# First attention of a two-layer kernel: scores six quarters behind the maxima instead of seven, and half of a copied pair queued behind the second unit's row of maxima

## The chip, the cores and the metric

The kernel runs on 1 core of one Trainium2 chip. The metric is the device time of one execution in microseconds (us), median of several runs. Before the change it is 447.12 us.

## The reference

Two transformer layers run one after the other on 1024 rows (2 batches of 512 tokens, width 256). Only the first part matters here, softmax attention with 16 heads of 16 dimensions; behind it come a mixture-of-experts layer, a linear attention and a second mixture of experts, which the change does not touch.

```python
q = (x @ Wq.T + bq).reshape(B, S, NH, HD).transpose(0, 2, 1, 3)
k = (x @ Wk.T + bk).reshape(B, S, NH, HD).transpose(0, 2, 1, 3)
v = (x @ Wv.T + bv).reshape(B, S, NH, HD).transpose(0, 2, 1, 3)
scores = jnp.einsum('bhqd,bhkd->bhqk', q, k) / np.sqrt(HD).astype(jnp.float32)
probs = jax.nn.softmax(scores, axis=-1)
ctx = jnp.einsum('bhqk,bhkd->bhqd', probs, v)
ctx = ctx.transpose(0, 2, 1, 3).reshape(B, S, NH * HD)
return ctx @ Wo.T + bo
```

## The kernel before

**The exact maximum.** Queries and keys are split into three bf16 parts each, and six products of parts, stacked in 96 rows (`QP`, `KP`), give a score. Softmax needs each query's maximum over the keys first. So every score is computed twice. A "maxima" matmul (line 1570) has queries in the output's partitions; VectorE (DVE) reduces it to one maximum a query (line 1117). The negative maxima of four heads, again as three bf16 parts (lines 1127 to 1130), are turned by TensorE (line 1611, `nm`), copied by ScalarE (ACT) into `NMT` (line 877), and moved by a DMA of SyncE's queue (SP, line 574) into three more rows of `QP`. The "score" matmul (line 1605) has keys in the partitions and reads 99 rows, so its result already has the maximum taken off. ScalarE takes the exponential (line 870), and a third product with the values (line 1624, `pv`) accumulates the context.

**Units and quarters.** A unit is four heads of one batch; there are `UN = 8`. A quarter of a unit is one block of 128 queries (for the maxima) or of 128 keys (for scores and context). A loop over `NQ` quarters is written out on each engine, and `quarter_of(q)` says what stands in quarter q: the maxima of quarter q, the scores of quarter q - `LAG`, the context product one quarter behind the scores, the turning back of a unit's context (`norm`, line 1632, taken up by DVE lines 1141 and 1142) two behind them. The negative maxima of a unit (`negmax`) come in the first quarter behind its four maxima, whatever `LAG` is. `NQ` is 32 + `LAG` + 4. The first seven quarters also hold the rest of the projections (line 1525) and the splitting of their results (ACT lines 840 and 845, DVE lines 1090, GpSimd (POOL) line 698).

**Order on TensorE.** In a quarter with maxima and scores the order is: maxima of head 0, score of head 0, maxima of head 1, score of head 1, and so on. Ahead of the first score of a unit TensorE waits for the DMA of line 574 (`negmax_loaded`). The maxima have three banks of PSUM, the scores three others. In a quarter that has maxima alone and neither values nor a projection, the one with q equal to `LAG` - 1, 14 small matmuls (line 1544, `keep_warm`) stand behind each half.

**Order on SP.** `move_part` moves the parts of one projection into `QP` or `KP`, 16 partitions at a time (line 538); `move_pair(i, hg)` does it for a query and a key projection: 12 DMAs of 64 KB for half of the heads, or of 128 KB for all eight. Pairs 0 and 2 (36 DMAs) belong to the first batch, pairs 4 and 6 to the second, whose maxima begin at quarter 16. Inside the loop, SP waits for `NMT`, issues the row of negative maxima, and then copies: pair 4 whole behind unit 0, pair 6 behind unit 1. From quarter 12 on it also issues pieces of the next layer's weights (line 557) and clears memory (line 560), each quarter's share after that quarter's last score.

```python
if kt == 0:
    pe.wait_ge(negmax_loaded[u], 16)
for h in range(4):
    if h and "max" in w:
        maxima(*w["max"], (h,))
    bank = wait_free(pe, ("s", u, kt, h))
```

Of the kernel before, what the change touches and what calls it, by code (L numbers as in the profile page):

```python
# [47 lines left out]

KR = 6 * HD
UN = 8  # L50
LAG = 7
NPT = 8


# [56 lines left out]
def quarter_of(q):  # L111

    out = {}
    if q < 4 * UN:
        out["max"] = divmod(q, 4)
    if q % 4 == 0 and 0 < q <= 4 * UN:
        out["negmax"] = q // 4 - 1
    if 0 <= q < 2:
        out["v"] = 1, q
    if 2 <= q < 6:  # L120
        out["project"] = q + 2
    if 3 <= q < 7:
        out["split"] = q + 1
    if 0 <= q - LAG < 4 * UN:
        out["score"] = divmod(q - LAG, 4)
    if 0 <= q - LAG - 1 < 4 * UN:
        out["pv"] = divmod(q - LAG - 1, 4)
    if 0 <= q - LAG - 2 < 4 * UN and (q - LAG - 2) % 4 == 3:
        out["norm"] = (q - LAG - 2) // 4
    if 0 <= q - LAG - 3 < 4 * UN and (q - LAG - 3) % 16 == 15:  # L130
        out["ctxT"] = (q - LAG - 3) // 16
    if 0 <= q - LAG - 4 < 4 * UN and (q - LAG - 4) % 16 == 15:
        out["wo"] = (q - LAG - 4) // 16
    return out
# [149 lines left out]
def two_layers(nc, d):  # L284
    uses = plan()
    ctx = ExitStack()
    with ctx:
# [200 lines left out]
        def wait_filled(eng, key):  # L488
            bank, n = uses.at[key]
            eng.wait_ge(filled[bank], n + 1)  # L490
            return bank

        def wait_drained(eng, key):
            bank, n = uses.at[key]
            eng.wait_ge(drained[bank], n + 1)
# [12 lines left out]
        def _(sp):  # L508
# [23 lines left out]
            def move_part(i, k, hg):  # L532
                qk, b, m = proj_key(i)
                heads = HP if m else HP // 2
                first = HP * m + heads * hg
                sp.wait_ge((part1_done, part2_done, part3_done)[k], i + 1)
                for g in groups[qk][k]:
                    sp.dma_start((QP, KP)[qk][b][HD * g:HD * g + HD, first:first + heads, :],  # L538
                                 PC[b][HD * heads * hg:HD * heads * hg + HD * heads, i % 4, S * k:S * k + S])\
                        .then_inc(parts_moved[i][hg], 16)  # L540

            def move_pair(i, hg=0):

                for j, k in ((i, 0), (i + 1, 0), (i, 1), (i, 2), (i + 1, 1), (i + 1, 2)):
                    move_part(j, k, hg)
# [22 lines left out]
            for q in range(NQ):  # L568
                w = quarter_of(q)
                if "negmax" in w:  # L570
                    u = w["negmax"]
                    wait_drained(sp, ("nm", u))
                    b, g = divmod(u, 4)
                    sp.dma_start(QP[b][KR:KR + 3, 4 * g:4 * g + 4, :].rearrange("a h (q t) -> a (h q) t", t=P),
                                 NMT[:, u % 2, :]).then_inc(negmax_loaded[u], 16)
                    if u == 0:
                        move_pair(4, 0)
                        move_pair(4, 1)
                    if u == 1:
                        move_pair(6)  # L580
                if q in paced:
                    wait_filled(sp, ("s", *w["score"], 3))
                    k = paced.index(q)
                    for piece, args in pieces[k * len(pieces) // len(paced):(k + 1) * len(pieces) // len(paced)]:
                        piece(*args)
# [1469 lines left out]
```

## Time and profile before

| what | us |
|---|---|
| median of 3 runs | 447.12 (446.03 to 448.12) |
| the profiled execution | 449.23 |
| its span | 447.5 |
| TensorE busy | 416.0 (93%) |
| VectorE busy | 236.0 (53%) |
| ScalarE busy | 166.7 (37%) |
| GpSimd busy | 88.5 (20%) |

The span runs from the first to the last instruction; 1.7 us of the profiled execution lie around it. The first attention's quarters run from about 23 to 150 us. Averages over the whole span say little of them: TensorE, VectorE and SP's queue each hold them up at some place, and what a change is worth there is read from the order of single instructions. A busy TensorE is not at its peak, because the ends of its matmuls are modelled; the distance between starts is the safer number.

### The profile page before, as it was taken

Reading aid. Unit: us, or ns where it says so; the run is one execution under the profiler, and the core shown is the slowest. Engines: PE = TensorE matmul, PEld = TensorE weight load, DVE = VectorE, ACT = ScalarE, POOL = GpSimd, SP = SyncE. Lnnn points to the kernel's source line nnn. Section 1 sums busy time; section 2 is a strip of 40 time slices with the busy share of each in tenths; the row PEclk is TensorE's granted clock in tenths of the full one; section 3 lists DMA queues with packets and bytes.
Section 4 is the critical chain, followed back from the end, with each engine's and each line's share of the span. In section 5 each row is a group of like instructions: output and inputs, shape, how many; then the busy total and the mean of one; then the engine's idle time right before and its main releaser. Section 6 shows DMA issues by size and latency. Waiting matters only on the chain.

```text
span 447.5 us, 6998 instructions
## 1 busy us (share of the span) xinstructions
PE 416.0 (93%) x2408; PEld 231.0 (52%) x2408; DVE 236.0 (53%) x545; ACT 166.7 (37%) x345; POOL 88.5 (20%) x101
## 2 busy tenths in 40 slices
PE   6988898999899799999999999899989998999993
PEld 5553222233422464566777756575666674354442
DVE  5399987987672247222222215787579542233331
ACT  2603766766479632103434375142202221211110
POOL 3496100000000001750000027830000051111112
PEclk9999999999999999998999999999999899999999
DMA  7249697553144820638997223263000035876530
GB/s 214 70 110 119 115 121 166 162 142 94 59 137 142 296 61 0 200 107 274 295 319 263 72 73 105 70 223 167 0 1 1 1 120 179 268 236 204 158 102 9
DMA packets 37849, 61.05 MB, mean 136 GB/s; under 512 B 5685, under 2 KB 24887, under 8 KB 37688
## 3 DMA queue, kind: packets, MB, share of 16 engines
q1 hardware_dynamic: 35080, 53.25, 42.1%
q0 software_dynamic: 2736, 7.35, 4.8%
q8 instruction: 21, 0.34, 0.3%
q14 instruction: 12, 0.10, 0.1%
HBM read 39.63 MB, written 15.03 MB: 122 GB/s over the span
## 4 chain that ended last, share of the span: by engine, by line
PE 68%; DVE 14%; issue 5%; DMA 5%; POOL 4%; SPq 2%; ACT 1%; POOLq 0%; DVEq 0%; ACTq 0%
PE ps L1509 28%; PE ps L1704 13%; DVE MX L1117 6%; PE ps L1624 5%; PE ps L1605 3%; POOL sorted_x L766 3%; PE ps L1570 3%; PE ps L1753 2%; DMA R<-NMT 2%; PE ps L1525 2%; PE ps L1724 2%; SPq L538 2%; PE ps L1897 2%; PE ps L1495 2%; PE ps L1920 1%
## 5 line engine op out<-in xcount | busy, mean ns | idle before, releaser
L1117 DVE TENSOR_REDUCE MX<-ps 128x1 f32<-128x512 f32 x128 | 79.6, 681 | 8.6 <-PE ps L1570 8.6
L870 ACT ACTIVATE R<-ps 128x512 f32<-128x512 f32 x128 | 66.7, 604 | 26.2 <-PE ps L1605 26.1
L1704 PE MATMUL ps<-R 128*64 (+2 forms) x364 | 63.9, 482 | 2.6 <-DMA R<-in_ffn 1.3
L766 POOL DMA_INDIRECT sorted_x<-rows_all,slot x24 | 23.6, 984 | 195.0 <-DVE slot L1255 129.8
L1307 DVE TENSOR_TENSOR R<-ps,R 128x176 f32<-128x176 f32 (+1 forms) x35 | 16.2, 462 | 77.4 <-ACT R L940 42.7
L1509 PE MATMUL ps<-R 128*128 x184 | 56.1, 430 | 0.7 <-issue 0.7
L1570 PE MATMUL ps<-R 96*128 96x512 bf16 x128 | 47.3, 382 | 4.5 <-DVE MX L1117 2.6
L1605 PE MATMUL ps<-R 99*128 99x512 bf16 x128 | 45.4, 380 | 3.9 <-DMA R<-NMT 2.2
L1704 PEld LDWEIGHTS ps<-R 128*64 128x64 f32 x364 | 27.0, 137 | 36.2 <-issue 29.3
L1509 PE MATMUL ps<-XT,R 128*128 128x512 f32 x88 | 40.5, 616 | 0.0
L1509 PEld LDWEIGHTS ps<-R 128*128 128x128 f32 x184 | 32.2, 194 | 7.6 <-issue 1.6
L1624 PE MATMUL ps<-R 128*32 128x512 f32 x256 | 34.1, 604 | 0.6 <-ACT R L870 0.6
L1570 PEld LDWEIGHTS ps<-R 96*128 96x128 bf16 x128 | 12.3, 97 | 39.3 <-DVE MX L1117 17.2
L940 ACT ACTIVATE R<-ps 128x176 f32<-128x176 f32 (+1 forms) x35 | 14.5, 413 | 48.3 <-PE ps L1704 28.5
L775 POOL DMA_INDIRECT R<-sorted_y,slot x16 | 15.5, 967 | 72.4 <-DMA sorted_y<-R 67.8
L1509 PEld LDWEIGHTS ps<-XT,R 128*128 128x128 f32 x88 | 17.1, 197 | 19.9 <-issue 19.8
L932 ACT ACTIVATE R<-ps 128x256 f32<-128x256 f32 x35 | 12.8, 380 | 38.2 <-PE ps L1724 26.2
L800 POOL DMA_INDIRECT out<-R,target x12 | 11.8, 981 | 60.0 <-DVE target L1314 46.8
L1509 PE MATMUL ps<-W,XT 128*128 128x256 f32 x96 | 22.7, 382 | 0.9 <-DVE rows_all L1043 0.9
L1428 DVE TENSOR_TENSOR R<-ps,R 128x2048 f32<-128x2048 f32 x8 | 18.3, 2285 | 7.9 <-PE ps L1897 7.9
L1605 PEld LDWEIGHTS ps<-R 99*128 99x128 bf16 x128 | 12.1, 98 | 17.9 <-issue 5.7
L1834 PE MATMUL ps<-R 128*128 128x256 f32 x96 | 21.2, 379 | 0.0
(206 smaller groups left out, 538.7 us busy)
## 6 DMA issues: line engine op xcount, KB each, us to landing
R<-in_ffn SPq DMA_DIRECT2D x26, 512.0 KB, 4.8
R<-in_ffn SPq DMA_DIRECT2D x20, 352.0 KB, 3.2
R<-in_gate SPq DMA_DIRECT2D x1, 4096.0 KB, 14.7
sorted_x<-blank SPq DMA_DIRECT2D x6, 514.0 KB, 6.0
R<-sorted_x SPq DMA_DIRECT2D x24, 128.5 KB, 2.8
R<-R SPq DMA_DIRECT2D x48, 64.0 KB, 2.6
R<-R SPq DMA_DIRECT2D x24, 128.0 KB, 6.0
sorted_x<-blank SPq DMA_DIRECT2D x12, 256.0 KB, 2.1
```

The source lines that it names most:

```text
L766: g.indirect_dma_start(sorted_x[n], bass.IndirectOffsetOnAxis(ap=slot[:, k, t:t + 1], axis=0), rows_all[:, t, 0:(H, ROW)[n]], None).then_i ...
L775: g.indirect_dma_start(bufs0[6][:, i, :], None, sorted_y, bass.IndirectOffsetOnAxis(ap=slot[:, k, t:t + 1], axis=0))\
L870: s.activation(PT[:, i % NPT, :], ps[:, bank, :], ACT.Exp, scale=1.0 / HD ** 0.5)\
L1117: v.reduce_max(MX[:, u, h, qt:qt + 1], ps[:, bank, :], AX.X).then_inc(drained[bank], 1)
L1307: v.tensor_tensor(hh[:, j % 2, 0:hw], up, sg[:, j % 2, 0:hw], ALU.mult).then_inc(drained[bank], 1)
L1428: v.tensor_tensor(PD[:, n % 2, :], ps[:, 0:SCORE_BANKS, :].rearrange("p k i -> p (k i)"), DT.rearrange("p h i -> p (h i)"), ALU.mult).then ...
L1509: ins = t_.matmul(out, lhsT, rhs, start=n == 0, stop=n == len(pairs) - 1, **kw)
L1570: t_.matmul(ps[:, bank, :], QP[b][0:KR, 4 * g + h, tok(qt)], KP[b][0:KR, 4 * g + h, :], start=True, stop=True).then_inc(filled[bank], 1)
L1605: t_.matmul(ps[:, bank, :], KP[b][0:KR + 3, 4 * g + h, tok(kt)], QP[b][0:KR + 3, 4 * g + h, :], start=True, stop=True).then_inc(filled[ban ...
L1624: ins = t_.matmul(ps[32 * h:32 * h + 32, 6, :], VA[:, TB * b + kt, col:col + 32], PT[:, (16 * u + 4 * kt + h) % NPT, :], start=kt == 0, st ...
L1704: ins = t_.matmul(out[SUB * c:SUB * c + SUB, :], lhsT[:, P * k + SUB * c:P * k + SUB * c + SUB], ws[c][:, k], start=k == 0, stop=k == w.sh ...
L1834: ins = t_.matmul(ps[:, bank, H * e:H * e + H], HS[:, m, tok(t)], sd0[:, m, :], start=m == 0, stop=m == MS - 1)
```

## The change

`LAG` goes from 7 to 6, and the second half of pair 4's copies moves from behind unit 0's negative maxima to behind unit 1's.

```diff
 UN = 8
-LAG = 7
+LAG = 6
@@
                     if u == 0:
                         move_pair(4, 0)
+                    if u == 1:
                         move_pair(4, 1)
-                    if u == 1:
                         move_pair(6)
```

On TensorE, where the projections end and the first scores begin (quarters 5 and 6). Line 1525 is the second half of the last projection, 1570 are maxima, 1605 scores. Before:

```order
L1525 MATMUL ps<-XT,W 128x512
L1570 MATMUL ps<-R 128x512 x2
L1544 MATMUL ps<-identity_bf 128x128 x14
L1570 MATMUL ps<-R 128x512 x2
L1544 MATMUL ps<-identity_bf 128x128 x14
L1570 MATMUL ps<-R 128x512
L1605 MATMUL ps<-R 128x512
```

Now:

```order
L1525 MATMUL ps<-XT,W 128x512
L1570 MATMUL ps<-R 128x512
L1605 MATMUL ps<-R 128x512
L1570 MATMUL ps<-R 128x512
L1605 MATMUL ps<-R 128x512
```

The first score stands behind one maxima matmul of quarter 6 instead of behind four and one of quarter 7, and the 28 small matmuls are gone, since quarter 5 (now `LAG` - 1) has a projection.

On SP's queue, from the last copies of the first batch (16x8x512) to the row of unit 2. `R<-NMT` are the rows of negative maxima of units 0, 1 and 2; 16x4x512 are the halves of pair 4, the second 16x8x512 is pair 6:

```order
 L538 DMA R<-R 16x8x512 x12
 L574 DMA R<-NMT 3x16x128
-L538 DMA R<-R 16x4x512 x24
+L538 DMA R<-R 16x4x512 x12
 L574 DMA R<-NMT 3x16x128
+L538 DMA R<-R 16x4x512 x12
 L538 DMA R<-R 16x8x512 x12
 L574 DMA R<-NMT 3x16x128
```

Between the rows of units 0 and 1 there are 12 copies instead of 24, and between the rows of units 1 and 2 there are 24 instead of 12. The pieces of weights further on shift by a quarter, by the same rule as before.

On VectorE, from the negative maxima of unit 1 (lines 1127 to 1130) to those of unit 2. Before:

```order
L1130 TENSOR_TENSOR NM<-nres,NM 128x16
L1117 TENSOR_REDUCE MX<-ps 128x1 x16
L1127 TENSOR_SCALAR NM<-MX 128x16
L1128 SCALAR_TENSOR_TENSOR nres<-MX,NM 128x16
L1129 CAST NM<-nres 128x16
L1130 TENSOR_TENSOR NM<-nres,NM 128x16
L1117 TENSOR_REDUCE MX<-ps 128x1 x4
L1141 RECIPROCAL RD<-ps 128x16
L1142 TENSOR_TENSOR rows_all<-ps,RD 128x4x64
```

Now:

```order
L1130 TENSOR_TENSOR NM<-nres,NM 128x16
L1117 TENSOR_REDUCE MX<-ps 128x1 x16
L1127 TENSOR_SCALAR NM<-MX 128x16
L1128 SCALAR_TENSOR_TENSOR nres<-MX,NM 128x16
L1129 CAST NM<-nres 128x16
L1130 TENSOR_TENSOR NM<-nres,NM 128x16
L1141 RECIPROCAL RD<-ps 128x16
L1142 TENSOR_TENSOR rows_all<-ps,RD 128x4x64
```

A unit's context is taken up directly behind the negative maxima of a later unit, and no longer one quarter of maxima behind them.

## Rows read from the trace of the kernel before

**Rows 1.** Chain that ended last, 56 to 73 us: start us, us, what

```profile
56.10 2.23 DMA R<-NMT
58.38 0.39 PE ps L1605
...
65.02 7.10 DMA R<-NMT
72.16 0.39 PE ps L1605
```

**Rows 2.** Timeline of TensorE, 41 to 46 us: start, duration, what, idle time before it

```profile
41.05 0.60 PE L1570 MATMUL ps<-R 96*128 96x512 bf16 x2
...
45.58 0.38 PE L1605 MATMUL ps<-R 99*128 99x512 bf16 x1 [1.17 <-issue]
```

**Rows 3.** Timeline of SP's queue, 38 to 64 us

```profile
38.73 0.89 SPq L574 DMA_DIRECT2D R<-NMT  x1
39.67 16.38 SPq L538 DMA_DIRECT2D R<-R  x24
56.10 0.75 SPq L574 DMA_DIRECT2D R<-NMT  x1
56.89 8.08 SPq L538 DMA_DIRECT2D R<-R  x12
```

**Rows 4.** Line 538 alone: the copy issued at 36.8 us

```profile
DMA to landing us min/median/max: 8.9/8.9/8.9
```

**Rows 5.** Line 538 alone: the copy issued at 64.4 us

```profile
DMA to landing us min/median/max: 7.6/7.6/7.6
```

**Rows 6.** Timeline of VectorE, 44 to 49 us

```profile
44.67 0.74 DVE L1090 SCALAR_TENSOR_TENSOR R<-ps,bias_col,R 128x512 f32<-128x512 f32 x1
45.33 0.68 DVE L1117 TENSOR_REDUCE MX<-ps 128x1 f32<-128x512 f32 x1
46.21 1.89 DVE L1117 TENSOR_REDUCE MX<-ps 128x1 f32<-128x512 f32 x3 [0.20 <-PE ps L1570]
48.13 0.17 DVE L1127 TENSOR_SCALAR NM<-MX 128x16 bf16<-128x16 f32 x1
```

**Rows 7.** Timeline of ScalarE at 50 us: the copy of unit 1's negative maxima

```profile
50.73 0.26 ACT L877 ACTIVATE NMT<-ps 48x128 bf16<-48x128 bf16 x1
```

**Rows 8.** Timeline of TensorE, one unit from quarter 20 on

```profile
87.18 0.39 PE L1570 MATMUL ps<-R 96*128 96x512 bf16 x1
...
89.27 0.24 PE L1611 MATMUL ps<-identity_bf,NM 128*48 128x128 bf16 x1
...
96.88 0.39 PE L1570 MATMUL ps<-R 96*128 96x512 bf16 x1
...
99.73 0.39 PE L1570 MATMUL ps<-R 96*128 96x512 bf16 x1
```

**Rows 9.** Timeline of TensorE at the end of the maxima

```profile
131.70 0.82 PE L1605 MATMUL ps<-R 99*128 99x512 bf16 x3
...
137.98 1.06 PE L1624 MATMUL ps<-R 128*32 128x512 f32 x8
...
139.95 1.06 PE L1624 MATMUL ps<-R 128*32 128x512 f32 x8
```

**Rows 10.** Timeline of SP's queue at unit 4's row

```profile
90.16 0.72 SPq L574 DMA_DIRECT2D R<-NMT  x1
```

**Rows 11.** Windows: us, TensorE busy (x), its weight loads, DVE, ACT, POOL, granted clock, DMA share, GB/s

```profile
202.00:204.00 2.00, 1.33 (x5) 0.86 (x6) 0.00 (x0) 0.44 (x2) 0.00 (x0) 0.91 0.77 161
204.00:206.00 2.00, 2.00 (x6) 1.13 (x6) 0.34 (x1) 0.70 (x2) 0.00 (x0) 0.50 0.99 371
206.00:208.00 2.00, 2.00 (x9) 1.32 (x8) 0.03 (x1) 0.33 (x2) 0.00 (x0) 0.74 1.00 288
...
444.00:446.00 2.00, 0.00 (x0) 0.00 (x0) 0.00 (x0) 0.00 (x0) 0.00 (x0) 1.00 0.00 0
446.00:448.00 2.00, 0.00 (x0) 0.00 (x0) 0.00 (x0) 0.00 (x0) 0.00 (x0) 0.50 0.00 0
```

## Prediction

> **What bounds the kernel now.** I read four views in this order: the chain that ended last, SP's timeline, TensorE's timeline from the first score to the end of the maxima, and the windows with the granted clock.
>
> The chain [rows 1] shows that two rows of negative maxima, and not TensorE, set the time between 56 and 72 us. Unit 1's row is issued at 56.10 and its first score starts at 58.38. Unit 2's is issued at 65.02 and waits 7.10 us to land; the score starts at 72.16. SP's timeline says why [rows 3]. It takes 0.67 us to issue a copy (8.13 us for 12, from 56.89 [rows 3] to 65.02 [rows 1]), whether it moves 64 or 128 KB. The small copies land at about that pace; the large ones don't. The last of them, issued at 64.36, lands 7.6 us later, at 72.0 [rows 5], and the row issued behind it lands 0.1 us later [rows 1]. The same holds at the start: the last large copy of the first batch is issued at 36.80 and lands 8.9 us later, at 45.7 [rows 4]; the row of unit 0 stands behind it at 38.73 [rows 3], and the first score starts at 45.58 [rows 2]. So a row on SP's queue lands with the copies ahead of it. Alone it takes 2.23 us [rows 1].
>
> Behind 72 us TensorE sets the pace. A quarter with maxima, scores and context takes 2.85 us (96.88 to 99.73), a unit 12.55 us (87.18 to 99.73) [rows 8], of which 4 x 2.85 are the quarters. Behind the maxima a quarter without them takes 1.97 us (137.98 to 139.95) [rows 9].
>
> **The change, part by part.** I follow one time, the start of unit 2's first score, and then what is left behind it.
>
> *First score.* It stands where it stood, at 45.58: its row is behind the same copies [rows 3, 4]. What changes is what TensorE has done by then. It has issued one of quarter 6's maxima (at 41.05 [rows 2]) instead of all four and one of quarter 7. The other three are queued behind the waiting score, and behind them on VectorE stand the remainder of the last projection and the maxima of quarter 7. VectorE reduces three maxima from 46.21 to 48.10, and before it goes on at once to unit 1's negative maxima at 48.13 [rows 6]. Now it still owes there one remainder (0.66, as from 44.67 to 45.33 [rows 6]) and four maxima at 0.6 each (1.89 for three [rows 6], 2.4 together): unit 1's negative maxima come 3.07 us later. They were copied by ScalarE at 50.73 to 50.99 [rows 7] and then lay waiting for SP until 56.10. Now they are copied at 54.06, and SP, with 12 copies less ahead of them, is free by 47.4 (39.67 plus 12 at 0.64), so the row is issued at 54.06.
>
> *Unit 1.* The row is there at 54.06 + 2.23 = 56.3. TensorE wants it at 57.4: its turning matmul stands 0.9 us ahead of the copy (the like pair is 89.27 and 90.16 [rows 8, 10]), at 53.2, and then come one context product (1.0), one quarter (2.85) and one maxima matmul. No wait; unit 1 starts 1.0 us earlier than at 58.38. This is the gain that the reordering has.
>
> *Unit 2.* SP now issues 24 copies behind that row instead of 12. The row of unit 2 was to land 16.06 us after unit 1's issue (56.10 to 72.16 [rows 1]). The 12 more small copies add one issue block of 8.13 us [rows 1, 3]; their data move inside it. 54.06 + 16.06 + 8.13 = 78.25. TensorE would be there 12.4 us after unit 1's start at 57.4 (four quarters of 2.85, and 1.0 for the turning matmuls and a pause for VectorE), at 69.8, and waits 8.4 us, with VectorE idle behind it. Against 72.16 that is **6.1 us later**. From below: if the small copies were issued at 0.64 and the large ones landed as before, 77.6. From above: the large copies of the first batch took 16.0 us from the first issue (11 times 0.64 ahead of 36.80, so 29.7) to the last landing (36.80 + 8.9 [rows 4]), these 15.1, so 79.2.
>
> *What is left then.* From unit 2's first score to the end of the maxima there were 17 quarters, now there are 18: **2.85 us more** [rows 8]. Behind the maxima there are 6 quarters instead of 7: **1.97 us less** [rows 9]. A unit's other 1.15 us (12.55 less 11.4 [rows 8]) are turning matmuls and two short pauses for VectorE. The taking up of a context moves next to the negative maxima on VectorE, which joins two pauses of TensorE of some 0.25 us into one of 0.4; I put 0.1 a unit at nothing. The rows of units 3 to 7 now have 1.0 + 2.85 + 0.2 + 0.2 = 4.2 us from the turning matmul to the first score; they need 0.9 + 2.23 = 3.1 [rows 1, 8, 10]. Hidden, with 1.1 us left. Unit 7 has no maxima beside it and so only 3.2 us; at most 0.4 us there.
>
> *The clock.* TensorE idles from 41.4 to 45.6 without the 28 small matmuls, and from about 70 to 78.2. In the windows from 202 to 208 us the granted clock goes to 0.50, the lower level of 1.2 GHz, and the three windows together lose 0.18 + 1.00 + 0.52 = 1.7 us of full speed [rows 11]. After the last matmul it is still 1.00 in the window 444 to 446 and 0.50 in the next [rows 11], so an idle time of some 4 us does not always bring it down there and 8 us will. For the second wait I take one such loss, **1.7 us**, all on the path, since TensorE is the bound there; ends 0.8 and 2.6 (half and one and a half times). For the first, the half-speed matmuls feed VectorE more slowly and put off unit 1's row and all behind it: I take **0.9 us**, ends 0 and 1.7.
>
> The Trainium skill, "TensorE: Matmul & The Clock Gate", Part 1, says that the idle array falls back to half its clock and that activity has to release it again; the trace agrees, with 0.50 in the window behind the last matmuls and the full clock while the engine is busy.
>
> Sum: 6.1 + 2.85 - 1.97 + 1.7 + 0.9 = **9.6 us**. The profiled execution of 449.2 would become 458.8; the median of 447.1, made of runs from 446.0 to 448.1, 456.7. All that follows the attention hangs on its end, so nothing behind takes the delay up.
>
> **The rivals.**
> 1. *The clock falls only at the second wait, or at neither.* For it: 1.17 us of idle [rows 2] and the first 4 us after the last matmul [rows 11] passed without a fall. Then 455.8 or 454.1. What decides is whether it is down when the quarters go on at 46 and at 78 us.
> 2. *The moved copies cost no time* (the other side: not slower). If the 12 small copies went out in the shadow of the large ones, unit 2's row would land at 54.06 + 16.06 = 70.1, TensorE would wait 0.3 us and start unit 2 2.0 us early: 447.1 - 2.0 + 2.85 - 1.97 gives **446.0** (446.9 with the first fall of the clock). It decides at 69.8: any landing before that is free. Against it: SP issues one copy after the other, 12 in 8.13 us [rows 1, 3], and 24 don't fit between 54.8 and 69.
> 3. *The row passes the copies' data.* Issued at 71.0 and landing 2.2 us later, at 73.2, it would let unit 2 start 1.2 us late: 447.1 + 1.2 + 2.85 - 1.97 + 0.9 = **450.1**. Against it: both rows behind large copies waited for them [rows 1, 4, 5].
> 4. *The shorter way from maxima to scores costs a wait in each unit.* The 1.1 us left go if the row lands behind a piece of weights; a wait of 0.6 us in five units gives 3 us more, **459.7**. Against it: such a piece is issued several us ahead of the row.
> 5. *The change does little*, because the quarters behind the wait run closer together than 2.85 us. I find no row for it.
>
> The Trainium skill, "DMA: Bandwidth & Descriptors", "Queues, rings and completion order", says that completion isn't first in, first out for one issuing engine; that alone would favour rival 3. It also says that on each DMA engine the descriptors are taken in the order of the ring, which speaks for the forecast, and the trace agrees with that: a row landed 7.10 us after its issue, 0.1 us behind the last copy.
>
> **How the numbers follow.** Forecast as summed, 0.50; rival 1, 0.33; rival 2, 0.04; rival 3, 0.03; rival 4, 0.06; rival 5, 0.04. The time is that of the forecast, **456.7 us**. The range goes from 453.0 (rival 1 without any fall, and the lower end of unit 2's landing) to 460.0 (rival 4, or both upper ends of the clock). Within 0.5%, about what a measurement of this kernel can tell from no change, are 444.9 to 449.4: the chance of faster by more is 0.02, of within 0.06 (rival 2 ends there, and half of rival 5), of slower 0.92. Some 0.89 of the chance lies in cases inside the range, less what their sizes may be off.
>
> **What would show it right or wrong.** In the profile of the changed kernel: the first score still at 45.6; unit 1's row issued at about 54 (55 with the clock down) and no wait at its first score; 24 copies behind it; a wait of 7 to 9 us ahead of unit 2's first score, ended by the row's DMA, at 78 to 79; a granted clock under 1 behind it; the maxima ending at 141 to 143 instead of 131.7; six quarters of scores alone. Wrong would be a row of unit 2 that lands before 77 us, an issue of unit 1's row long before 54, or a first score that moves.

## The result, and the profile after

| | before | after |
|---|---|---|
| median, us | 447.62 (4 runs, 446.03 to 448.32) | 459.94 (4 runs, 458.44 to 460.81) |
| the profiled execution | 449.23 | 460.81 |
| its span | 447.5 | 459.1 |

The ratio is 1.0295, with a 95% interval from 1.0253 to 1.0337: slower by 12 to 13 us. (The ratio is an estimate of its own and not the quotient of the two medians, which is 1.0275.) All medians and ratios in this document are of executions in the faster of the two states that the chip shows. The forecast was slower by 9.6 us, 456.7 in a range of 453.0 to 460.0. The measured median is just inside the range, but the measured ratio on the 447.1 of the forecast is 460.3, just above it. The direction, the place and the mechanism came as written; the size did not: the landing of unit 2's row and both losses of the clock were put too small.

The chain that ended last shows the new wait (start us, us, what). It answers to [rows 1]:

```profile
73.19 0.61 SPq L538
73.84 7.93 DMA R<-NMT
...
81.83 0.61 PE ps L1605
```

Unit 2's row is issued at 73.84, after an unbroken string of copies, and lands 7.9 us later. Its first score starts at 81.83, where it was 72.16. SP's timeline answers to [rows 3]:

```profile
39.60 0.89 SPq L574 DMA_DIRECT2D R<-NMT  x1
40.54 8.14 SPq L538 DMA_DIRECT2D R<-R  x12
56.42 0.75 SPq L574 DMA_DIRECT2D R<-NMT  x1
57.22 16.58 SPq L538 DMA_DIRECT2D R<-R  x24
73.84 0.75 SPq L574 DMA_DIRECT2D R<-NMT  x1
```

From 48.7 to 56.4 SP issues nothing: it waits for unit 1's negative maxima, which are not there, while 12 copies stand behind them that could have gone out (in experiment 1, with the same lag, they are issued in this time). TensorE's timeline answers to [rows 2]. Its first part is the first score, its second part unit 2's:

```profile
41.93 0.38 PE L1570 MATMUL ps<-R 96*128 96x512 bf16 x1
46.35 0.58 PE L1605 MATMUL ps<-R 99*128 99x512 bf16 x1 [4.04 <-issue]
...
51.85 0.57 PE L1570 MATMUL ps<-R 96*128 96x512 bf16 x1
52.25 0.38 PE L1605 MATMUL ps<-R 99*128 99x512 bf16 x1
...
71.84 0.39 PE L1570 MATMUL ps<-R 96*128 96x512 bf16 x1
81.83 0.61 PE L1605 MATMUL ps<-R 99*128 99x512 bf16 x1 [9.59 <-DMA R<-NMT]
...
86.61 0.39 PE L1570 MATMUL ps<-R 96*128 96x512 bf16 x1
```

A matmul of 512 columns is 0.6 us long where it is 0.38 elsewhere: from 46.35 to 52 and again from 81.83 to 86. The windows (columns as in [rows 11]) say why:

```profile
42.00:44.00 2.00, 0.31 (x2) 0.00 (x0) 1.83 (x3) 0.73 (x2) 0.10 (x2) 1.00 1.14 126
44.00:46.00 2.00, 0.00 (x0) 0.00 (x0) 0.00 (x0) 0.47 (x1) 1.13 (x1) 0.85 1.20 119
46.00:48.00 2.00, 1.65 (x4) 0.58 (x5) 0.60 (x1) 0.77 (x2) 0.00 (x0) 0.50 1.17 133
48.00:50.00 2.00, 2.00 (x6) 0.73 (x5) 1.68 (x4) 1.49 (x3) 0.00 (x0) 0.50 0.96 135
50.00:52.00 2.00, 2.00 (x6) 0.73 (x5) 1.99 (x4) 1.64 (x4) 0.81 (x1) 0.50 0.06 8
52.00:54.00 2.00, 2.00 (x13) 0.37 (x11) 1.76 (x7) 1.27 (x3) 0.80 (x2) 0.94 0.00 0
...
76.00:78.00 2.00, 0.00 (x0) 0.00 (x0) 0.00 (x0) 0.00 (x0) 0.00 (x0) 0.53 1.15 123
...
84.00:86.00 2.00, 2.00 (x11) 0.29 (x9) 1.13 (x2) 1.19 (x2) 0.00 (x0) 0.50 0.07 7
```

The granted clock falls to its lower level in both idle times and stays there about 5 to 6 us after the work has come back, although the engine is then busy. VectorE's timeline answers to [rows 6]:

```profile
43.15 0.69 DVE L1117 TENSOR_REDUCE MX<-ps 128x1 f32<-128x512 f32 x1
47.40 0.69 DVE L1117 TENSOR_REDUCE MX<-ps 128x1 f32<-128x512 f32 x1 [3.57 <-PE ps L1570]
...
50.37 2.77 DVE L1117 TENSOR_REDUCE MX<-ps 128x1 f32<-128x512 f32 x4
53.18 0.17 DVE L1127 TENSOR_SCALAR NM<-MX 128x16 bf16<-128x16 f32 x1
```

It has one of quarter 6's maxima, waits 3.6 us for the next, and comes to unit 1's negative maxima at 53.2 instead of 48.1.

### The profile page after: what moved, and what is told of

Same layout as the page of the kernel before. It is cut to its first block, busy times and chain, and to the rows that moved or that the text cites. A ratio compares the mean times of both kernels' runs of the same rounds, so it can differ in the third digit from the quotient of the medians.

```text
span 459.1 us, 6942 instructions
## 1 busy us (share of the span) xinstructions
PE 418.3 (91%) x2380; PEld 231.5 (50%) x2380; DVE 236.3 (51%) x545; ACT 167.5 (36%) x345; POOL 88.3 (19%) x101
## 4 chain that ended last, share of the span: by engine, by line
PE 66%; DVE 13%; issue 6%; DMA 5%; SPq 4%; POOL 3%; ACT 2%; POOLq 0%; DVEq 0%; ACTq 0%
PE ps L1509 27%; PE ps L1704 13%; DVE MX L1117 5%; PE ps L1624 4%; PE ps L1570 4%; PE ps L1605 4%; SPq L538 3%; POOL sorted_x L766 3%; PE ps L1525 3%; DMA R<-NMT 2%; PE ps L1753 2%; PE ps L1495 2%; PE ps L1724 2%; PE ps L1897 2%; PE ps L1920 1%
## 5 line engine op out<-in xcount | busy, mean ns | idle before, releaser
L1117 DVE TENSOR_REDUCE MX<-ps 128x1 f32<-128x512 f32 x128 | 80.1, 683 | 24.2 <-PE ps L1570 24.1
L1605 PE MATMUL ps<-R 99*128 99x512 bf16 x128 | 48.6, 402 | 14.3 <-DMA R<-NMT 10.0
L1570 PE MATMUL ps<-R 96*128 96x512 bf16 x128 | 49.9, 401 | 3.1 <-DVE MX L1117 2.3
L932 ACT ACTIVATE R<-ps 128x256 f32<-128x256 f32 x35 | 12.8, 380 | 37.4 <-PE ps L1724 26.2
L800 POOL DMA_INDIRECT out<-R,target x12 | 11.8, 981 | 60.0 <-DVE target L1314 46.2
```

The source lines that it names most:

```text
L1117: v.reduce_max(MX[:, u, h, qt:qt + 1], ps[:, bank, :], AX.X).then_inc(drained[bank], 1)
L1570: t_.matmul(ps[:, bank, :], QP[b][0:KR, 4 * g + h, tok(qt)], KP[b][0:KR, 4 * g + h, :], start=True, stop=True).then_inc(filled[bank], 1)
L1605: t_.matmul(ps[:, bank, :], KP[b][0:KR + 3, 4 * g + h, tok(kt)], QP[b][0:KR + 3, 4 * g + h, :], start=True, stop=True).then_inc(filled[ban ...
```

## Experiments

I call "the first attention" the time from the first maxima matmul to the last turning matmul of a context (line 1632). It is 126.6 us before (23.35 to 149.96) and 138.1 us after (24.21 to 162.31), 11.5 us more. What stands around it is not steady: it takes from 316.5 to 321.0 us in the profiled executions below (320.9 before, 321.0 after), so medians and the first attention don't agree to the microsecond. A part of that goes with the clock: behind the first attention the windows of the profile before lose 5.9 us of full speed, those of the fastest kernel below 1.1. What an edit in the first attention does is therefore read from the first attention, and the medians stand beside it. Each "before" below is that kernel's median in the same comparison.

**1. The two halves of the change, apart.** The lag alone:

```diff
-LAG = 7
+LAG = 6
```

> The lag of six alone; both halves of pair 4 stay behind unit 0's row of negative maxima. Theory (the 12 copies moved between the rows of units 1 and 2, and not the lag, make the large wait): unit 2's first score starts at about 72 to 73 us as in the kernel before, because its row is issued at 65 and lands behind the same copies; one more quarter beside the maxima (2.85) and one less behind them (2.3) leave 448 us, at most 449.5 with the first fall of the clock. Rival (the shorter lag itself costs, since the first score blocks the maxima and VectorE): most of the 12 us stay, 455 us or more.

Measured: 447.99 against 447.56, ratio 1.003 (0.9988 to 1.0071). SP's timeline:

```profile
40.59 15.79 SPq L538 DMA_DIRECT2D R<-R  x24
56.52 0.75 SPq L574 DMA_DIRECT2D R<-NMT  x1
57.31 8.75 SPq L538 DMA_DIRECT2D R<-R  x12
68.81 0.75 SPq L574 DMA_DIRECT2D R<-NMT  x1
```

Unit 2's row is issued when it is ready, at 68.81 and not at 65 as expected, behind copies that have been issued by 66.06, and the first score of the unit starts at 72.40 without a wait. The first score of all still waits (46.30, after 3.94 us), and the first attention takes 126.5 us, as long as before. So the lag with its block at the start costs nothing that shows in the end. The copies alone:

```diff
                     if u == 0:
                         move_pair(4, 0)
+                    if u == 1:
                         move_pair(4, 1)
-                    if u == 1:
                         move_pair(6)
```

> The lag of seven as before; only the second half of pair 4's copies is moved behind unit 1's row. Theory: unit 1's row is issued when it is ready, at 51, and TensorE's wait of 1.0 us there goes; unit 2's row is issued 17.4 us after it, at 68.4, and waits 7.9 us, so unit 2's first score starts at 76.3 instead of 72.2: 451.8 us, and 453.9 if the clock falls in the wait of some 6 us. Rival (the moved copies cost nothing as long as the lag is seven): 446.6.

Measured: 451.74 against 447.56, ratio 1.0105 (1.0042 to 1.0167). The wait list of TensorE between 30 and 165 us (line, waited for, total, times, longest) names it:

```profile
PE ps L1605 <- DMA R<-NMT: 5.3, 1, 5.3
```

Unit 2 starts at 75.91 (expected 76.3), and the granted clock is down from about 73 us on. With the clock down 453.9 was expected, 2.2 us too much: counted from the first maxima matmul (24.34 here, 23.35 before), unit 2 starts only 2.8 us later than before, and what is left behind it takes 1.7 us more. The first attention takes 131.0 us. So the copies cost 4 us at a lag of seven and, since the lag alone costs none, 12 at a lag of six. The two do not add up: the lag makes unit 1's negative maxima late (issued at 56.4 against 51.7 here), and the 24 copies are queued behind them.

**2. The first fall of the clock.** Small matmuls ahead of the first score's wait, in the changed kernel:

```diff
+                    if u == 0 and kt == 0:
+                        keep_warm(("s", 0, 0, 0), 60)
                     if kt == 0:
                         pe.wait_ge(negmax_loaded[u], 16)
```

> The changed kernel with 60 small matmuls ahead of the wait for unit 0's row, which fill the first 4 us of idle time. Theory (the clock at 0.50 from 45 to 52 us put off unit 1's row by 1.6 us, and all behind it): the clock stays at 1.00 there, unit 1's row is issued 8.5 us after the first score instead of 10.1, and the time is 1.6 us shorter, 458.3. Rival (VectorE, not the clock, set when unit 1's row is ready): the row is issued 10.1 us after the first score as before and the time stays 459.9.

Measured: 458.21 against 447.56, ratio 1.0259 (1.0196 to 1.0323). The first score, unit 1's first score, and SP's issue of unit 1's row:

```profile
41.09 3.51 PE L1544 MATMUL ps<-identity_bf 128*128 128x128 bf16 x60
44.78 0.39 PE L1607 MATMUL ps<-R 99*128 99x512 bf16 x1 [0.18 <-DMA R<-NMT]
...
56.62 0.38 PE L1607 MATMUL ps<-R 99*128 99x512 bf16 x1
```

```profile
53.35 0.75 SPq L574 DMA_DIRECT2D R<-NMT  x1
54.15 15.75 SPq L538 DMA_DIRECT2D R<-R  x24
```

The row is issued 8.57 us after the first score (53.35 less 44.78); in the changed kernel it is 10.07 (56.42 less 46.35). The prediction's steps without the clock gave 8.48. Unit 1's first score comes 11.84 us after the first one (56.62 less 44.78), in the changed kernel 13.30 (59.65 less 46.35). So the first fall costs 1.5 us on the path, and the rival is out.

**3. Both falls.** The same, and 150 small matmuls ahead of unit 2's wait.

> The changed kernel with small matmuls in both idle times: 60 ahead of unit 0's row and 150 ahead of unit 2's. Theory: the granted clock stays at 1.00 in the first attention; the first part takes off 1.7 us as measured, and behind unit 2's row the quarter that took 4.8 us from its first score takes 2.6, so 2.1 us more go: 456.1. The wait for unit 2's row itself stays. Rival (behind the second wait it is VectorE and ScalarE that start slowly, not the clock): 458.2.

Measured: 453.71 against 446.40, ratio 1.0149 (1.0083 to 1.0216). The median is 2.4 us lower than expected, and the first attention 4.2 us shorter than after the change (133.9 against 138.1, expected 3.8). Unit 2's first quarter, here:

```profile
79.53 0.39 PE L1609 MATMUL ps<-R 99*128 99x512 bf16 x1 [0.99 <-DMA R<-NMT]
79.76 0.38 PE L1570 MATMUL ps<-R 96*128 96x512 bf16 x1
...
82.16 0.39 PE L1570 MATMUL ps<-R 96*128 96x512 bf16 x1
```

It takes 2.63 us to the next quarter; in the changed kernel it takes 4.78 (81.83 to 86.61). The second fall costs 2.15 us. What stays, some 7 us more than before, is the row of unit 2 that lands late; the small matmuls fill that wait and don't shorten it.

**4. What in the queue holds the row.** The two groups of copies behind unit 1's row in the other order:

```diff
                     if u == 1:
-                        move_pair(4, 1)
                         move_pair(6)
+                        move_pair(4, 1)
```

> The changed kernel with the two groups of copies behind unit 1's row in the other order: the 12 large ones of pair 6 first, then the 12 small ones of pair 4. The number of copies ahead of unit 2's row stays 24. Theory (of the 25 us from unit 1's row to unit 2's landing 17.4 are SP's issuing and 5.6 the data of the large copies that are still under way): unit 2's row is issued at 73.8 as before, lands 2.3 to 3 us later instead of 7.9, and the time is 5 to 5.6 us shorter, 454.3 to 454.9, and up to 2.1 less again if the shorter wait leaves the clock up. Rival (a row waits about 8 us behind any 24 copies, whatever their size): 459.9.

Measured: 453.36 against 447.56, ratio 1.0153 (1.0085 to 1.0222); 453.36 is about 6.6 us below the changed kernel. SP's timeline, and the row in the chain:

```profile
54.83 0.75 SPq L574 DMA_DIRECT2D R<-NMT  x1
55.62 16.64 SPq L538 DMA_DIRECT2D R<-R  x24
72.30 0.75 SPq L574 DMA_DIRECT2D R<-NMT  x1
```

```profile
72.30 2.30 DMA R<-NMT
```

The issuing takes as long as before (17.47 us from row to row, 17.42 in the changed kernel), and the row now lands 2.30 us after its issue instead of 7.93. So 5.6 us of the way are the large copies' data, and the first attention is shorter by as much (132.5 against 138.1); the rest of the way is SP's issuing. TensorE still idles 4.02 us there, and the clock falls again.

**5. Fewer copies between the rows.** Pair 6 one unit later:

```diff
                     if u == 1:
                         move_pair(4, 1)
+                    if u == 2:
                         move_pair(6)
```

> The changed kernel with pair 6's copies moved on, behind unit 2's row: so 12 small copies stand between the rows of units 1 and 2, and the large ones behind. Theory: unit 2's row is issued when it is ready and there in time, TensorE waits for no row of units 1 and 2, and the time is that of the lag alone, 448 us (447 to 449.5); unit 3's row lands behind the large copies with at most 0.5 us of wait. Rival (the order of rows and copies only moves the wait from unit 2 to unit 3): a wait of several us ahead of unit 3's first score and 451 us or more.

Measured: 451.88 against 446.40, ratio 1.0127 (1.007 to 1.0184). The rival was right. Units 1 and 2 wait for nothing, and unit 3 does, where I had allowed 0.5 us:

```profile
PE ps L1606 <- DMA R<-NMT: 4.4, 2, 4.0
```

```profile
67.18 7.73 SPq L538 DMA_DIRECT2D R<-R  x12
74.95 2.11 SPq L557 DMA_DIRECT2D R<-in_ffn  x4
78.81 0.79 SPq L574 DMA_DIRECT2D R<-NMT  x1
```

The last of the large copies, issued at 74.3, lands after:

```profile
DMA to landing us min/median/max: 7.8/7.8/7.8
```

That is at 82.1, and unit 3's first score starts at 86.36. I had counted the large copies' 15 us and left out the pieces of weights that SP issues right behind them (line 557, 352 KB each), which stand ahead of unit 3's row too. The first attention takes 130.9 us. With the lag of seven:

> The same order of copies as in e6_spread, with the lag of seven. Theory: the waits of 1.0 and 1.2 us for the rows of units 1 and 2 go and nothing else changes: 2.2 us less than before, 445.3. Rival (TensorE's waits only move, to VectorE's maxima): 447.5.

Measured: 445.67 against 446.40, ratio 0.9984 (0.9943 to 1.0026), which can't be told from no change. The first attention takes 124.8 us, 1.8 less than before: both waits are gone, and unit 3's is 0.42 us, as its score comes a quarter later.

**6. The first row out from behind the large copies.** Two of pair 2's six groups (6 of its 12 DMAs) ahead of unit 0's row, the rest behind it, in the order of experiment 5:

```diff
-            move_pair(2)
+            move_pair(2, some=slice(0, 2))
@@
                     if u == 0:
+                        move_pair(2, some=slice(2, 6))
                         move_pair(4, 0)
```

> The order of e6_spread with the lag of six, and unit 0's row taken out from behind the large copies of the first batch: 6 of the 12 copies of pair 2 are issued ahead of it, 6 behind it. Theory (the lag of six cannot pay because the first score waits for its row until 46, in either kernel): the row lands 2.3 us after its issue at about 41, the first score starts at 42 or before, VectorE is never without maxima, the clock stays up; the waits of 2.2 us at units 1 and 2 are gone and one quarter of scores moves off the end (2.0 to 2.3): 443.2 us. Rival (the score in the quarter with VectorE's projections costs as much as it saves): 445.3.

Measured: 448.4 against 446.40, ratio 1.004 (1.0007 to 1.0072); expected 443.2. The first score starts at 41.07 and the clock stays up, as expected, but unit 3 waits 4.2 us, as in experiment 5, and the clock falls behind it:

```profile
PE ps L1607 <- DMA R<-NMT: 4.5, 2, 4.2
```

**7. Pair 6 in halves.** Now the large copies are never all ahead of one row:

```diff
                     if u == 1:
                         move_pair(4, 1)
                     if u == 2:
-                        move_pair(6)
+                        move_pair(6, some=slice(0, 2))
+                    if u == 3:
+                        move_pair(6, some=slice(2, 6))
```

> As e8_early_lag6, but pair 6's 12 large copies are halved: 6 behind unit 2's row, 6 behind unit 3's. Theory (e8_early_lag6 gave its gain back at unit 3, whose row waited 4.2 us behind the large copies and 2 us more of clock followed): no unit waits by more than 0.5 us for its row, the clock stays at 1.00 through the first attention, and the first attention (first maxima to last turning matmul of a context, 126.6 us before, 127.9 in e8) takes 121.7 us; the time is 442.5 us, about 4.5 less than before. Rival (the wait moves on to unit 4): 446 or more.

Measured: 440.77 against 447.08, ratio 0.9867 (0.9836 to 0.9898): faster than both kernels, by 6 us than before. The first attention takes 122.0 us, 4.6 less than before. The other 1.7 us of the median lie outside it, and no run ties them to the edit. SP issues rows 1 to 3 as soon as they are ready, and TensorE's list has 0.3 us left for all eight rows:

```profile
51.13 0.75 SPq L574 DMA_DIRECT2D R<-NMT  x1
51.93 8.08 SPq L538 DMA_DIRECT2D R<-R  x12
63.42 0.75 SPq L574 DMA_DIRECT2D R<-NMT  x1
64.21 3.84 SPq L538 DMA_DIRECT2D R<-R  x6
68.10 3.57 SPq L557 DMA_DIRECT2D R<-in_ffn  x4
75.84 0.79 SPq L574 DMA_DIRECT2D R<-NMT  x1
```

```profile
PE ps L1609 <- DMA R<-NMT: 0.3, 1, 0.3
```

**8. The same without the lag, and without the early row.**

> The same order of rows and copies as in e9_halves_lag6, with the lag of seven. Theory (the order of the queue and the lag are separate gains): the waits of 1.0, 1.2 and the idle time of 1.2 us ahead of the first score are gone, the first attention takes 124.3 us, the time is 2.3 less than before; the lag of six in e9_halves_lag6 is worth 2.0 to 2.5 us beside it. Rival (with the row early the lag makes no difference, since VectorE is the bound in the shared quarters): both kernels within 0.5 us of each other.

Measured: 445.69 against 447.08, ratio 0.9976 (0.995 to 1.0002), which can't be told from no change; the first attention takes 124.6 us. So in the first attention the order of the queue is worth 2.0 us, and the lag 2.6 us beside it. By the medians it is 1.4 and 4.9 us; that the lag itself gives more than the 2.6 is not shown. The rival is out either way.

> As e9_halves_lag6, but unit 0's row stays behind all 12 large copies of pair 2, as in the changed kernel. Theory (the first score blocks quarter 6's maxima until 46, VectorE loses 3 us and the clock falls for 1.6 us, but TensorE's other waits are gone): the first attention takes 126.2 us, about 4.5 us more than in e9_halves_lag6, and the time is that of before within 1 us. Rival (the block at the first score is made good later, since TensorE and not VectorE bounds the shared quarters): within 1 us of e9_halves_lag6.

Measured: 445.67 against 447.08, ratio 0.9968 (0.9942 to 0.9993); the first attention takes 125.8 us, 3.8 more than with the early row (4.5 expected). The block at the first score and the fall of the clock behind it take back what the lag gives.

## Why the prediction was wrong in size

**The first score stays.** Right: it waits for the same row behind the same copies, 45.58 before and 46.35 after; the first maxima is later by as much (23.35 and 24.21). Taking the row out from behind the copies moved it to 41.07.

**VectorE and unit 1's row.** Right: 8.48 us from the first score to the row's issue were worked out, 8.57 measured with the clock held up.

**Unit 1 without a wait, the gain of 1.0 us.** The wait is gone, the gain is not: its first score starts 13.3 us after the first one, where it was 12.8 before and 11.8 was worked out. The clock took it: with the clock held up it is 11.84 (experiment 2).

**Unit 2's row.** The step "54.06 + 16.06 + 8.13 = 78.25" failed, and it is the largest single miss. From the issue of unit 1's row to the first score of unit 2 it has 24.2 us; measured are 25.4 (56.42 to 81.83), 1.2 more. The 12 small copies took 8.9 us (57.22 to 66.08) and not 8.13, the 12 large ones 7.8 and not 8.13, and the row landed 7.93 us after its issue, where I had kept 7.10 from before. The upper end for this step, 79.2, was 0.95 us above it, also too little.

**The clock.** The step "I take 0.9 us" for the first fall and "one such loss, 1.7 us" for the second failed too: measured 1.5 and 2.15, 1.05 us more together. I had taken the loss of a fall with work on both sides [rows 11] for one that begins in an idle time. The engine came back to a clock that was already down and worked 5.9 us at half speed (46.35 to 52.25), and 4.8 us the second time.

**What is left behind unit 2.** I had +2.85 - 1.97 + 1.7 = 2.6; from unit 2's first score to the last turning matmul it took 77.80 us before and 80.48 after, 2.7 more. That this agrees is luck, since two parts were off against each other: with the clock held up it is 78.35, and 78.31 with the lag alone (experiment 1), so the lag's own account is +0.5 and not +0.9.

**The sum.** The misses are 0.6 and 0.45 for the clock and 1.2 for the queue, less 0.35 and rounding: 9.6 becomes 11.5, the measured growth of the first attention. That alone gives 458.6, inside the range. The medians grew by 12.3, and the ratio makes 13.2 of it: 0.8 to 1.7 us more, which lie outside the first attention or in which executions were profiled (their growth was 11.6), and no run settles which. The range had room for little of that. Its upper end, "rival 4, or both upper ends of the clock", is right for rival 4; both upper ends of the clock give only 458.4, and 459.3 with the upper end of unit 2's landing. Rival 1, with a chance of 0.33, did not come: both falls did. Rival 3, a row that passes the copies' data, is out by the 7.93 us themselves, and experiment 4 shows what they are made of. Rival 4, a wait in each unit, is out too: units 3 to 6 waited for no row, unit 7 for 0.4 us, as allowed. Rivals 2 and 5 would have needed a row by 69.8 or a short wait.

**Two rules cited.** The Trainium skill, "TensorE: Matmul & The Clock Gate", Part 1, has the idle array fall back to half its clock and activity release it; both halves of that are in the windows above. What the prediction read from the rows beside it, "the full clock while the engine is busy", goes too far: TensorE is busy at 0.50 from 204 to 206 us [rows 11], and again from 48 to 52 us after the change. The Trainium skill, "DMA: Bandwidth & Descriptors", "Queues, rings and completion order", has the descriptors of one DMA engine taken in the order of its ring; the row that landed 7.93 us after its issue behind large copies, and 2.30 us behind small ones, agrees with it.

## What to carry to other kernels

A queue in program order makes every transfer wait for two things: the instruction ahead of it that is itself waiting, and the data of what was issued last. Work out a small, urgent transfer's landing from both, put bulk where its data are done before the next urgent one is ready, and count everything that the queue issues in between. Where an order of the queue and a software lag are changed together, test each alone and then the best pair: here the lag was worth nothing in the old order (ratio 1.003), and 2.6 us of the first attention once its first transfer was free and no row stood behind bulk. An idle time of TensorE in which the clock falls costs more than its own length: here 1.5 us more behind 4.0 us of idle time, and 2.15 behind 9.6.

## What was not expected

- Ahead of the first score an idle time of 3.8 to 4.1 us brought the clock down in five kernels (the changed kernel, experiment 1 with the lag alone, 4, 5 with the lag of six, and the last one of 8). In the changed kernel it was down 3.1 us after the last matmul, in experiment 5 only about 1 us after the work had come back. Before the change it was still full 5 us after the last matmul of the kernel, where the prediction had counted 4: that matmul ends at 440.7, and the window up to 446 has 1.00 [rows 11].
- At the first fall the windows lose 3.1 us of full speed between 46 and 54 us (1.0 in each of three and 0.1 in the fourth), but the path only 1.5, since VectorE, at 0.6 us a maximum, was the slower one for a part of it: it waited for TensorE by only 0.16 us ahead of each of the last two of quarter 6's maxima.
- The order of two groups of copies, with nothing else changed, is worth 6 us, although both orders move the same bytes in the same 16.6 us of issuing.
- Taking copies out from ahead of a row can waste the queue: SP stood idle for 7.7 us in the changed kernel with 12 copies behind a row that was not ready.
